# Sending routed rows two at a time between the result scatters, and a third PSUM bank for the units behind the attention

### What is the reference?

```python
x = x + ga * attention(layernorm(x) * (1 + ca) + sa)      # causal, 16 heads of 8
h = layernorm(x) * (1 + cb) + sb
logits = relu(h @ Wr1 + br1) @ Wr2 + br2
tg, ti = top_k(softmax(logits), 2);  tg = softmax(tg / 2)
out = silu(h @ Ws1 + bs1) @ Ws2 + bs2                      # shared expert
for e in range(8):
    he = silu(h @ We1[e] + be1[e]) @ We2[e] + be2[e]
    out = out + sum(tg * (ti == e), -1)[:, None] * he
x = x + gb * out
```

### Which lines change?

Four edits. The group-three sends, so far issued in one block of eight behind that group's "pf", and the group-four sends, so far one block of eight in step 9 of the tile loop, go to the waiting list; the "score" step that is left takes one, and each tile's "tail" takes up to two ahead of its scatter. The fourth group's `add_bias` on GpSimd moves from step 9 to step 27. The ring of the extra units behind the attention has three banks instead of two. In return the transposed rows use one bank instead of two, and the second tile's transpose comes behind the first tile's up-projection.

```diff
@@ unit_banks
         if last:
-            b = (3, 0)[chain % 2]
+            b = (3, 0, 2)[chain % 3]
             chain += 1
...
         if not last:
-            turned = [last_of.get(1), last_of.get(2)]
+            turned = last_of.get(1)
@@ GpSimd
                 elif kind == "pf":
-                    for m in range(8):
-                        send(t, m // 2, m % 2)
-                    if t == 3:
-                        add_bias(t)
+                    sends += [(0, (t, m // 2, m % 2)) for m in range(8)]
                 elif kind == "tail":
+                    for _ in range(min(2, len(sends))):
+                        send(*sends.pop(0)[1])
+                    if t == ROUTED - 12:
+                        add_bias(3)
                     scatter(t)
@@ ScalarE
-                act.activation(xTg[:, i % 2, :], mx[:, 1 + i % 2, 0:P], ACT.Copy).then_inc(s["xt_done"], 1)
+                act.activation(xTg[:, i % 2, :], mx[:, 1, 0:P], ACT.Copy).then_inc(s["xt_done"], 1)
...
                 elif kind == "begin":
                     o_out(*weighed.pop(0)[1])
                     x_copy(0)
-                    x_copy(1)
                     act.wait_ge(s["w2_in"], 16 * 9)
                     act.activation(turned[:, 0:1], ident[:, 0:1], ACT.Silu)
                 elif kind == "first":
                     silu_tile(0)
+                    x_copy(1)
@@ TensorE
                 pe.wait_ge(rows_in[i % XR], 16 * (i // XR + 1))
-                if i < 2:
-                    pe.wait_ge(*freed(LAST_TURN[i]))
+                if i:
+                    pe.wait_ge(s["xt_done"], i)
                 else:
-                    pe.wait_ge(s["xt_done"], i - 1)
-                pe.transpose(mx[:, 1 + i % 2, 0:P], xrow[:, i % XR, 0:C], ident[:, :]).then_inc(s["xt_ready"], 1)
+                    pe.wait_ge(*freed(LAST_TURN))
+                pe.transpose(mx[:, 1, 0:P], xrow[:, i % XR, 0:C], ident[:, :]).then_inc(s["xt_ready"], 1)
...
                 elif kind == "begin":
                     turn_rows(0)
-                    turn_rows(1)
                 elif kind == "first":
                     up_tile(0)
+                    turn_rows(1)
```

### What did one profiled run look like?

One profiled execution on the slowest core, in us unless ns is written; L12 is line 12 of the kernel. 1 busy time (PEld: TensorE's weight loads), 2 busy tenths in 40 slices (PEclk: granted clock), 3 DMA queues, 4 the chain that ended last, 5 costly groups with the idle time before them and its releaser, 6 DMA issues.

```text
span 450.9 us, 9287 instructions
## 1 busy us (share of the span) xinstructions
PE 395.9 (88%) x2889; PEld 230.7 (51%) x2889; DVE 324.0 (72%) x1187; ACT 266.0 (59%) x609; POOL 142.6 (32%) x237
## 2 busy tenths in 40 slices
PE   4679889989999999999899899988988999999910
PEld 3244433444443534534534444333776889999900
DVE  5686898898787888787896987363575675556537
ACT  3352757657576657566566576774756655555642
POOL 2250350010100110180378260007526475333510
PEclk9999999999999999999999999999999999999965
DMA  5434221034030210200210010562320133210153
GB/s 149 146 93 141 73 61 49 1 96 152 3 107 1 60 50 0 84 27 0 71 58 23 15 37 7 195 181 60 90 65 19 48 89 90 78 35 29 34 178 120
DMA packets 28459, 31.76 MB, mean 70 GB/s; under 512 B 4491, under 2 KB 23027, under 8 KB 27907
## 3 DMA queue, kind: packets, MB, share of 16 engines
q1 hardware_dynamic: 25707, 26.11, 19.9%
q0 software_dynamic: 2272, 4.67, 3.1%
q10 hardware_dynamic: 432, 0.39, 0.3%
HBM read 21.04 MB, written 9.85 MB: 69 GB/s over the span
## 4 chain that ended last, share of the span: by engine, by line
PE 58%; DVE 14%; issue 11%; DMA 5%; ACT 5%; POOL 4%; SPq 2%; DVEq 1%; POOLq 0%; ACTq 0%
PE oacc L1583 12%; PE mx L1534 11%; PE sc L1563 10%; PE oacc L1729 6%; PE sc L1716 5%; DVE masked L1168 3%; DVE mxp L1172 2%; PE sc L1568 2%; PE mx L1592 2%; PE sc L1683 2%; POOL slot_rows L692 2%; ACT osb L842 1%; DMA S<-q_parts 1%; PE mx L1683 1%; DVE parts L1430 1%
## 5 line engine op out<-in xcount | busy, mean ns | idle before, releaser
L833 ACT ACTIVATE pr<-sc 128x512 f32<-128x512 f32 (+1 forms) x304 | 157.5, 580 | 93.0 <-PE sc L1568 52.8
L1534 PE MATMUL mx<-S 72*128 72x512 bf16 (+3 forms) x384 | 111.7, 328 | 12.0 <-DVE mxp L1168 3.9
L1168 DVE CUSTOM_DVE_ANT_0 masked<-mx,later 128x128 f32<-128x128 f32 (+3 forms) x256 | 111.8, 485 | 13.2 <-PE mx L1534 12.3
L1563 PE MATMUL sc<-S 75*128 75x512 bf16 (+3 forms) x384 | 110.5, 328 | 0.6 <-ACT pr L833 0.3
L1172 DVE TENSOR_REDUCE mxp<-mx 128x1 f32<-128x512 f32 x128 | 82.5, 684 | 24.2 <-PE mx L1534 23.7
L1583 PE MATMUL oacc<-pr,vb 128*32 128x512 f32 (+3 forms) x768 | 72.9, 492 | 0.0
L1534 PEld LDWEIGHTS mx<-S 72*128 72x128 bf16 x384 | 34.1, 97 | 52.6 <-DVE mxp L1168 17.5
L897 ACT ACTIVATE pr<-sc,bcur 128x128 f32<-128x128 f32 x156 | 44.5, 368 | 25.3 <-PE sc L1716 25.3
L1563 PEld LDWEIGHTS sc<-S 75*128 75x128 bf16 x384 | 35.3, 97 | 46.9 <-issue 23.5
L698 POOL DMA_INDIRECT token_results<-S,xrow x39 | 38.8, 995 | 53.1 <-DVE S L1307 51.3
L629 POOL CAST neg<-negm 128x16 bf16<-128x16 f32 x16 | 3.1, 196 | 141.8 <-DVE negm L1181 141.8
(11 more groups left out here) (245 smaller groups left out, 457.0 us busy)
## 6 DMA issues: line engine op xcount, KB each, us to landing
S<-q_parts SPq DMA_DIRECT2D x48, 96.0 KB
S<-k_parts SPq DMA_DIRECT2D x21, 192.0 KB
xrow<-slot_rows SPq DMA_DIRECT2D x39, 64.5 KB, 1.9
S<-in_we SPq DMA_DIRECT2D x1, 2048.0 KB, 9.3
S<-in_we SPq DMA_DIRECT2D x4, 512.0 KB, 9.8
parts<-token_results SPq DMA_DIRECT2D x4, 512.0 KB, 5.4
x_sb<-in_x SPq DMA_DIRECT2D x4, 256.0 KB, 3.9
out_y<-attn SPq DMA_DIRECT2D x4, 256.0 KB, 2.3
```

What stands on the lines that cost most here:

```text
L833: act.activation(pr[:, group % NBUF, h:h + n, at:at + w], src, ACT.Exp, scale=float(DK) ** -0.5).then_inc(s["exp_done"], 1)
L1168: ins = dve.tensor_tensor_reduce(masked[:, d % 2, w * m:w * m + w], unit[a][:, w * m:w * m + w], later[:, HALF - w:HALF], 1.0, LOWEST, ALU ...
L1534: ins = pe.matmul(dst[:, w * m:w * m + w], S3[0:CROSS, r3, 1, q:q + P], S3[0:CROSS, r3, 0, kk:kk + w], start=(m == 0), stop=True, skip_gro ...
L1563: ins = pe.matmul(dst[:, w * m:w * m + w], S3[0:CROSS + 3, r3, 0, kk:kk + P], S3[0:CROSS + 3, r3, 1, q:q + w], start=(m == 0), stop=True, ...
```

### How long did it take before?

| | |
|---|---|
| median of 3 runs | 452.16 us (451.2 to 454.96) |
| the profiled execution's own time | 452.63 us |
| its span in the profile | 450.9 us |
| busy TensorE / VectorE / ScalarE / GpSimd | 395.9 / 324.0 / 266.0 / 142.6 us |
| result scatters on GpSimd (39) | 38.8 us busy, 995 ns each |
| row sends on GpSimd (32) | 31.6 us busy, 989 ns each |
| end of the attention, begin of the tile loop | about 315 us |

### What was expected?

TensorE was taken to bound the tile loop, with the way from group four's slots to tile 17 setting the end. The terms gave 452.2 + 3.8 - 1.8 = 454.2 us; the forecast was 454.0 us, range 450.8 to 456.4.

### Did it help?

Run time went up by 0.75%.

The changed kernel takes 456.35 us in the median of 16 runs (453.31 to 461.92); the kernel before takes 453.08 us beside it (451.2 to 458.47, 16 runs). The ratio is 1.0075, 95% interval 1.0044 to 1.0107: slower by 0.75%. A repeat (10 runs against 19) gave 455.96 against 452.81 us, ratio 1.0045 (1.0003 to 1.0088). The first profile of the changed kernel (span 461.7 us) fell into an execution whose TensorE clock was lowered in many places far from the change; the repeat's profile (its own time 454.17 us, span 452.4 us, clock 1.00 up to the tile loop, as before) is therefore the one set beside the kernel before.

The account below looks back on a forecast made before the run.

Parts of the forecast that it names:

- The place in the queue: Between group four's eight GpSimd sends: three scatters of 1.27 us each make tile 17 come 3.8 us later.
- The moved bias addition: Group four's bias addition, moved to a later step of the tile loop: claimed to be worth nothing by itself.
- Everything behind it follows on a full TensorE: Tile loop behind tile 17: group four's way to tile 17 sets the end, TensorE stays full afterwards; no extra loss counted.
- The third bank: Shared expert's up-projections, ahead of group four's slots: removes 2.4 us of TensorE's bank waits, counted as 1.8 us gained.
- its sentence on a faster outcome: All 2.4 us of bank waits return, ScalarE's earlier table load gives 0.5, sends lose one place (1.3 us): 450.6 us.
- its sum: Whole kernel: 452.2 + 3.8 (tile 17 later) - 1.8 (bank waits gone) = 454.2 us.
- The third group's sends: Spread over the first four tiles: should end near 337 us, well ahead of tile 9's transpose at 346.

### Why the prediction came out as it did

The forecast was 454.0 us against a median of 452.16, slower by 0.4%; measured was slower by 0.75% (0.44 to 1.07%). The direction and the main cause were right, the size was too small.

**The main cause.** The rows of the routing's fourth group reach DRAM in eight GpSimd transfers, and tile 17 can't be loaded before the last. Three result scatters of about 1.27 us each now stand between them on the same engine. With these eight put back in one block, and the rest of the change kept, the kernel took 451.07 us against 454.92 before (ratio 0.9942); with these eight spread alone, and their bias addition moved, it took 461.38 us (1.0200). That spread is what makes the changed kernel slower: it brings tile 17 3.26 us later, and TensorE loses more behind the wait. The rest of the change makes the kernel faster. The Trainium skill's page "Perfetto Trace Analysis" (section What "DMA-bound" means) names an issuing engine whose track is solid with DMA slices as a bound of its own, and says that such a slice is descriptor generation and not the movement of data. The trace agrees on the solid track, with transfers of 0.96 us following each other 0.30 us apart; what is done within a slice no run here shows.

**The place in the queue: right.** The prediction said that three places of 1.27 us bring tile 17 3.8 us later. With the eight sends in one block and all else as changed, tile 17's transpose starts 13.98 us behind the first send; with three scatters in between it is 17.79, which is 3.81 us more, and with two 16.57.

**The moved bias addition: two effects that nearly cancel.** The prediction had called this move worth nothing. Against the kernel before (14.53 us) the transpose comes only 3.26 us later and not 3.8, because the last send lands sooner: 2.30 us behind its start instead of 2.98. In the two kernels where GpSimd does the bias addition straight behind the last send, that landing took 2.98 and 2.83 us; in the six where the addition comes much later, 2.27 to 2.37 us, whether the sends stood in one block (2.35) or not. The move is the one part that these six share and the two lack; why the landing is longer was not tried by itself. On the other side, the addition now runs beside a VectorE copy for which TensorE's next up-projection waits. That 4-column copy takes 1.69 us there, against 0.16 us one step earlier, and this step lasts 3.24 us from transpose to transpose where its neighbours last 2.79: 0.45 us lost. All six kernels with the late addition have one such step (3.23 or 3.24 us). In the two with the early addition the slow copy (1.76 us in both) falls ahead of tile 17, where TensorE has to wait for the rows anyway, and the step of tile 27 lasts 2.79 us. So about 0.5 us is won and 0.45 us lost: the term came near nothing by luck, since the prediction named neither.

**"Everything behind it follows on a full TensorE": this step failed.** The prediction took TensorE at its full speed behind tile 17. In fact it sat idle for 4.1 us and came back at the 1.2 GHz level: the first groups of eight products took 1.71 and 1.25 us instead of 0.89, and the transpose 0.48 instead of 0.33, together 0.82 + 0.36 + 0.15 = 1.3 us of the 1.64 us that the stretch from tile 17 to the end grew. The rest is the 0.45 us of the moved bias addition, to 0.1 us. With four unused products ahead of that transpose, which fill 3.6 us of the wait, the clock stayed at 1.00 and the stretch took 80.50 us (81.73 without them, 80.09 before), while tile 17 came no earlier. That is shown by the traces alone: the kernel with the unused products took 454.87 us against 454.92 (ratio 1.0002, 0.9959 to 1.0045), and this interval overlaps the changed kernel's. The Trainium skill's page "TensorE: Matmul & The Clock Gate" (Part 1, The HAM clock gate) says that the array, once idle, is clocked at 1.2 GHz instead of 2.4 and must be kept busy to come back; the trace agrees, with a granted clock of 0.52 behind the wait and 1.00 where the wait was filled. How much is lost is not the same each time: 1.3 us here, 3 x 0.82 = 2.5 us (2.6 with the transpose) in the kernel with the fourth group's spread alone, whose wait was as long, and 2.8 us with three sends at a time, whose wait was 2.9 us.

**The third bank: too small.** The prediction counted 1.8 us of 2.4 us of waits for a bank, since VectorE might give some of it back to waiting. Nothing was given back: all 2.4 us of waits are gone, and from the copy of the last attention output to the fourth group's first send the changed kernel takes 3.34 us less, with TensorE waiting 0.9 us for the first tile's rows in both traces. With the banks alone the whole kernel took 450.94 us against 454.92 (ratio 0.9924). About 0.3 us more comes from the start of the loop, where the third tile's transpose stands 4.32 us behind the start of that copy instead of 4.58. ScalarE's table load there moved by 0.56 us (1.46 us behind that start instead of 2.02, since the second tile's copy no longer stands ahead of it), of which the prediction counted 0.5 in its sentence on a faster outcome; TensorE got about half. The last 0.7 us was not followed up.

**How the errors met.** In the two undisturbed traces -3.34 + 3.26 + 1.64 and -0.06 make +1.5 us, and the prediction's +2.0 from its sum lies close to it by luck: the gain by the banks was undersized by 1.5 us and the delay of tile 17 oversized by 0.5, while the 1.64 us behind tile 17 were missed. The medians differ by more, 3.3 us and 3.2 us, and the fastest executions by 2.1 (453.31 against 451.20) and 1.9 us (453.68 against 451.79). With the longer fall of the clock, 2.5 instead of 1.3 us, the sum of the traces would be +2.7 us, 0.6%, inside both intervals. Whether that is what most executions do was not shown, for the changed kernel has two profiles and each of the others one; this part of the size stays open.

**What was rightly taken as worth nothing.** The third group's sends, spread over the first four tiles, cost nothing visible: with them spread the way from the copy to the first send is 38.01 us, in a block 38.20 (two traces without a wait for the first tiles' rows). No wait for tile 9's rows shows: the last of these sends starts at 331.97 us, tile 9's transpose at 342.96.

### What carries over to other kernels?

On an engine that issues transfers in order, interleave only what nobody waits for: here the scatters were late for no one, and the sends were what the next stage waited for, so each scatter put between them cost its full place of 1.27 us. When a change makes TensorE wait in the middle of dense work, add to the wait what the clock takes behind it (1.3 to 2.8 us here), or fill the wait with products that nobody reads (the trace got 1.2 us back by it; a gain of the whole kernel was not shown). Before moving work to an idle place of one engine, look at what runs beside it: the bias addition cost nothing ahead of a wait and 0.45 us in a dense stretch. And try the parts of a change alone: the bank ring was worth 0.8% by itself, and was hidden under the other part's loss.

### What did the runs show of the hardware?

A wait of 2.9 us was followed by a longer stretch at half clock (0.50 over 5.3 us) than one of 4.1 us in the changed kernel (0.52 over 2.9 us), while a second kernel with a wait of 4.1 us had 0.50 over 5.4 us. So in these three traces the length of the slow stretch does not follow the length of the wait. In a fourth, the changed kernel's first profile, the clock was still 1.00 for the 1.1 us behind a wait of 4.0 us and then 0.51 over 3.2 us. Waits of 0.2 to 0.6 us at the same place left the clock at 1.00.

An indirect transfer from GpSimd that is followed at once by a tensor operation on the same engine (the bias addition, 1.29 us) landed 2.98 and 2.83 us behind its start in the two kernels that had it so, and 2.27 to 2.37 us in the six where the next instruction was another transfer.

While GpSimd ran that addition of 512 columns, VectorE's copy of 4 columns beside it took 1.69 us in the changed kernel and 1.76 us in the kernel before, against 0.15 to 0.33 us in the steps around.
